# Attention with a gated feed-forward: another order of work at the end of the program

**Profiler page.** The page is one execution under the profiler, slowest core; times in us unless marked ns, Lnnn a source line. Parts: engine busy times, 40 slices in busy tenths (PEclk is TensorE's granted clock), DMA queues, the critical chain, the costliest instruction groups (busy, mean ns, idle before and its releaser), DMA issues.

```text
span 542.6 us, 10244 instructions
## 1 busy us (share of the span) xinstructions
PE 513.1 (95%) x3658; PEld 179.8 (33%) x3658; DVE 331.4 (61%) x921; ACT 505.4 (93%) x573; POOL 61.0 (11%) x181
## 2 busy tenths in 40 slices
PE   8888999999999999999999999999999999899993
PEld 5422333333333333333233333333232233222321
DVE  5786864777767688667877688655736520315022
ACT  1789999999999999999999999999999999999991
POOL 4300001200401010011301010000400000000000
PEclk9989999999999999999999999999999999999996
DMA  8065300012452012030342212020241300000000
GB/s 232 7 218 192 116 21 2 21 70 87 137 194 78 21 40 98 21 118 1 92 143 72 85 40 98 22 108 10 59 176 60 116 21 21 21 0 21 1 2 22
DMA packets 27577, 38.78 MB, mean 71 GB/s; under 512 B 2434, under 2 KB 11523, under 8 KB 27523
## 3 DMA queue, kind: packets, MB, share of 16 engines
q1 hardware_dynamic: 25936, 36.97, 20.6%
q10 hardware_dynamic: 1586, 1.13, 0.7%
HBM read 19.21 MB, written 18.87 MB: 70 GB/s over the span
## 4 chain that ended last, share of the span: by engine, by line
PE 39%; ACT 30%; issue 21%; DVE 7%; DVEq 1%; ACTq 0%; DMA 0%
ACT probs L967 28%; PE heads_o L840 18%; PE scores L823 8%; PE misc L685 4%; PE misc L694 3%; PE misc L652 1%; PE scores L767 1%; PE misc L700 1%; DVE post_room L1244 1%; DVE full L1088 1%; ACT tanh_y L902 1%; DVE tanh_gate L1191 1%; DVE gate L1198 1%; DVE joined_x L1249 1%; DVE post_room L1238 1%
## 5 line engine op out<-in xcount | busy, mean ns | idle before, releaser
L967 ACT ACTIVATE probs<-scores 128x1024 f32<-128x1024 f32 x512 | 481.5, 1043 | 10.1 <-PE scores L823 5.9
L840 PE MATMUL heads_o<-probs,v_ring 128*32 128x512 f32 x2048 | 273.6, 606 | 8.3 <-ACT probs L967 5.6
L823 PE MATMUL scores<-q_ring,k_ring 32*128 32x512 f32 x1024 | 130.1, 497 | 5.8 <-ACT probs L967 4.8
L823 PEld LDWEIGHTS scores<-q_ring,k_ring 32*128 32x128 f32 x1024 | 49.2, 181 | 221.0 <-ACT probs L967 179.1
L840 PEld LDWEIGHTS heads_o<-probs,v_ring 128*32 128x32 f32 x2048 | 41.1, 108 | 56.8 <-ACT probs L967 29.3
L1223 DVE STREAM_TRANSPOSE heads_t<-heads_o 128x512 f32<-128x512 f32 x32 | 23.0, 717 | 55.1 <-PE heads_o L840 54.9
L685 PE MATMUL misc<-w_ffn,gate 128*128 128x128 f32 x192 | 40.0, 312 | 0.7 <-DVE gate L1198 0.7
L652 PE MATMUL misc<-wqkv,xT_ring 128*128 128x128 f32 (+1 forms) x146 | 33.9, 323 | 0.8 <-DVEq L1094 0.8
L578 POOL COPY v_ring<-v_all 128x32 f32<-128x32 f32 x128 | 24.9, 248 | 70.0 <-PE heads_o L840 60.8
L685 PEld LDWEIGHTS misc<-w_ffn,gate 128*128 128x128 f32 x192 | 26.6, 189 | 18.0 <-issue 16.9
L1088 DVE STREAM_TRANSPOSE full<-b_sq 32x128 f32<-32x128 f32 x96 | 29.0, 303 | 1.9 <-POOL b_sq L572 0.2
(11 more groups left out here) (141 smaller groups left out, 315.2 us busy)
## 6 DMA issues: line engine op xcount, KB each, us to landing
q_ring<-q_rows SPq DMA_DIRECT2D x31, 256.0 KB, 3.0
k_ring<-k_rows SPq DMA_DIRECT2D x30, 256.0 KB, 3.4
k_rows<-a_parts SPq DMA_DIRECT2D x8, 512.0 KB, 3.9
q_rows<-a_parts SPq DMA_DIRECT2D x8, 512.0 KB, 3.9
k_rows<-b_parts SPq DMA_DIRECT2D x8, 512.0 KB, 3.4
q_rows<-b_parts SPq DMA_DIRECT2D x8, 512.0 KB, 3.8
x_all<-in_x SPq DMA_DIRECT2D x8, 256.0 KB, 6.5
out<-joined_x SPq DMA_DIRECT2D x8, 256.0 KB, 2.3
```

The source lines that it names most:

```text
L823: last = nc.tensor.matmul(scores[:, (g + j // 2) % SRING, j % 2, :], k_ring[rows, q, t * P:(t + 1) * P].bitcast(F32R), q_ring[rows, q, :]. ...
L840: last = nc.tensor.matmul(heads_o[j * VW:(j + 1) * VW, :], v_ring[:, q, t, j, :], probs[:, (2 * n + j // 2) % PRING, j % 2, :], start=t == ...
L967: nc.scalar.activation(probs[:, g % PRING, :, :], scores[:, (i * GROUPS + g) % SRING, :, :], ACT.Exp, scale=SCORE_SCALE).then_inc(probs_re ...
```

**Timings so far.**

| what | before |
|---|---|
| median of three runs | 545.87 us |
| the profiled execution, its time | 544.42 us |
| its span | 542.6 us |
| TensorE busy | 513.1 us (95%) |
| ScalarE busy | 505.4 us (93%) |
| VectorE busy | 331.4 us (61%) |
| mean granted TensorE clock | 0.989 |

**Task.**

```python
xn = layernorm(x)                                   # x: 4 x 1024 x 128, f32
qkv = xn @ Wqkv.T + bqkv                            # 16 heads of 8
q, k = rms_norm(q, qn_w), rms_norm(k, kn_w)
o = softmax(q @ k.T / sqrt(8)) @ v                  # per head
s = o @ Wproj.T + bproj
h = silu(xn @ w_gate.T / 127) * (xn @ w_up.T / 127) # 384 hidden, int32 weights
g = silu(h @ w_down.T / 127)
out = x + s * g
```

**Modification.** The last unit leaves the shared functions. VectorE transposes its attention tile by tile, releasing TensorE for each; TensorE first issues eight small matmuls on the identity into a bank that nothing reads, and then projects each tile into a bank of its own. Bias times gate plus x is computed into `joined_x` at step 30 of the last unit, ahead of the last heads; after each projection two VectorE operations on 128x128 complete the tile. The store goes out in two halves, and SyncE reads the flag before them instead of after them.

```diff
+        def flag_of(engine):
             engine.wait_ge(flag_ready, 1)
-            flag = engine.value_load(unsafe[0:1, 0:1], min_val=0, max_val=1)
+            return engine.value_load(unsafe[0:1, 0:1], min_val=0, max_val=1)
+
+        def general_path(engine, run, flag=None):
+            flag = flag_of(engine) if flag is None else flag
...
             run_bodies(body)
-            store_out(UNITS - 1)
-            sp.wait_ge(out_stored, (UNITS + 1) * 16)
             sp.wait_ge(k_stored, UNITS * K_STORED)
             sp.wait_ge(q_stored, UNITS * Q_STORED)
-            general_path(sp, run_general)
+            flag = flag_of(sp)
+            for h in range(2):
+                some = slice(h * T // 2, (h + 1) * T // 2)
+                sp.wait_ge(out_ready, UNITS - 1 + some.stop)
+                sp.dma_start(out_v[UNITS - 1][:, some, :], joined_x[:, some, :]).then_inc(out_stored, 16)
+            sp.wait_ge(out_stored, (UNITS + 2) * 16)
+            general_path(sp, run_general, flag)
...
             weigh_v(STEPS - 1, UNITS - 1)
+            keep_warm(8, banks[:, 4, :])
             for t in range(T):
-                piece_of("proj", 0, t, UNITS, LAST_JOBS)
+                pe.wait_ge(attn_ready, UNITS + t)
+                nc.tensor.matmul(banks[:, t, 0:D], attnT[:, t * P:(t + 1) * P], wproj[:], start=True, stop=True
+                                 ).then_inc(last_proj, 1)
...
+            last_tiles = slice((UNITS - 1) * T, UNITS * T)
+
+            def last_rest():
+
+                dve.wait_ge(out_stored, UNITS * 16)
+                nc.vector.scalar_tensor_tensor(joined_x[:], g2_all[:, last_tiles, :], 0.5,
+                                               bproj_b[:].unsqueeze(1).broadcast_to([P, T, D]), ALU.mult, ALU.mult)
+                dve.drain()
+                nc.vector.tensor_tensor(joined_x[:], joined_x[:], x_all[:, last_tiles, :], ALU.add)
+                dve.drain()
+
+            def last_heads():
+
+                dve.wait_ge(probs_used, UNITS * STEPS)
+                heads_apart().then_inc(o_free, 1)
+                over_sums(slice((QUADS - 1) * HD, QUADS * HD))
+                for t in range(T):
+                    tile = attn[:, t * T:(t + 1) * T, :].rearrange("p b c -> p (b c)")
+                    nc.vector.transpose(attnT[:, t * P:(t + 1) * P], tile).then_inc(attn_ready, 1)
+
+            def last_join(t):
+
+                dve.wait_ge(last_proj, t + 1)
+                nc.vector.scalar_tensor_tensor(joined_t[:, t, :], banks[:, t, 0:D], 0.5, g2_all[:, (UNITS - 1) * T + t, :],
+                                               ALU.mult, ALU.mult)
+                dve.drain()
+                nc.vector.tensor_tensor(joined_x[:, t, :], joined_x[:, t, :], joined_t[:, t, :], ALU.add
+                                        ).then_inc(out_ready, 1)
...
                     if i == UNITS - 1 and n == LAST_G2_STEP:
                         gate_of_y(i)
+                        last_rest()
...
             run_bodies(body)
-            take_heads(QUADS - 1, UNITS - 1)
-            join(UNITS, LAST_JOBS)
+            last_heads()
+            for t in range(T):
+                last_join(t)
             general_path(dve, run_general)
```

More of the change, by code:

```diff
@@ L161, in plan_of @@
     return FIRST_PLAN if i == 0 else SECOND_PLAN if i == 1 else PREP_PLAN
-LAST_JOBS = Jobs([("proj", 0)], sum(len(plan_of(i).jobs) for i in range(UNITS)))
 def attention_ffn(nc, x, WqkvT, bqkv, WprojT, bproj, qn_w, kn_w, w_gateT, w_upT, w_downT, out, force_general=False):
@@ L303, in attention_ffn @@
         attn_ready = sem("attn_ready")
+        last_proj = sem("last_proj")
         norm_loaded = sem("norm_loaded")
@@ L396, in run_bodies @@
                 body(i, plan_of(i), jobs_of(i))
-        def general_path(engine, run):
+        def flag_of(engine):
             engine.wait_ge(flag_ready, 1)
-            flag = engine.value_load(unsafe[0:1, 0:1], min_val=0, max_val=1)
+            return engine.value_load(unsafe[0:1, 0:1], min_val=0, max_val=1)
+        def general_path(engine, run, flag=None):
+            flag = flag_of(engine) if flag is None else flag
             with engine.If(flag > 0):
```

**Outcome.** Run time stayed within half a per cent, down by 0.49%.

The changed kernel takes 543.15 us (median of six runs, 541.3 to 543.9), the kernel before 545.71 us (median of six, three more than the 545.87 us above rests on; 544.92 to 545.93). The ratio is 0.9951 with a 95% interval of 0.9935 to 0.9967: faster by 2.6 us.

The account below looks back on a forecast made before the run. Only the tail, a serial chain of VectorE, TensorE, VectorE and a store, could move, with VectorE setting the pace from 534.95; savings of 1.2 + 0.8 + 0.1 = 2.1 us gave 543.8 us, range 543.1 to 544.5.

Parts of the forecast that it names:

- the work ahead of the last heads costs nothing: Step 30 of the last unit: adding bias and x ahead hides in idle time, where VectorE waits anyway.
- the eight warming matmuls take about 1.8 us and hold the clock: TensorE before the last projection: 16 records, 532.2 to 534.0, done as the first tile is ready; clock should still be full.
- The strongest way to a slower kernel: Tail: clock falls before warming, matmuls take about 4 us, joins end 539.6, half store lands slower; 546.3 us; chance of slower 0.02.
- VectorE sets the pace once the transposes are done: Tail from 534.95: two VectorE passes of 0.29 us and a drain per tile, about 0.69 us, four times, to 537.7.
- the store would end 0.1 us sooner for its half size: Last half store: lands about 2.4 us after leaving, much as the whole one did; 0.1 us saved for the smaller store.
- 0.8 us of the flag's read would go: After the last store lands: SyncE no longer loads the flag (0.48 us); 0.8 of 1.2 us to the span's end goes.
- the predicted 2.1 us: Tail's total saving: 1.2 us from the earlier last store, 0.8 us from the flag, 0.1 us for the smaller store.

**Why the prediction was right in direction and too small in size.**

**The main cause.** The change saved 2.6 us (545.71 to 543.15 us), of which the traces show 2.3 us behind the start of the last heads (10.4 to 8.1 us). Three parts make it, of about the same size, each measured in one execution of a kernel that differs in it alone. The projection runs at full clock: with only the eight warming matmuls added to the kernel before, it took 1.13 us instead of 2.05 us, and the joins ended 0.92 us earlier. How much of this the matmuls are worth in other executions is open: the projection ran at a granted clock of 1.00 in all five profiles with them, and in one of the three without. One VectorE pass of 0.69 us and its drain left the tail: with only the addition of bias and x moved ahead, the joins also ended 0.92 us earlier, 0.13 us of it by a slightly quicker projection. And SyncE's read of the flag left the end: read behind the stores again, it stood between the landing and the branch for 0.9 us (540.8 to 541.7). The order tile by tile adds 0.17 us (joins of 4.75 us against 4.92 us with everything whole), and the store in halves showed no gain. The three parts, 0.92 + 0.79 + 0.9 = 2.6 us, and the 0.17 us of the tiles make 2.8 us; in the profiled execution the last half store took some of that back: it was waited for 2.4 us, the whole one before 1.9 us.

**That the work ahead of the last heads costs nothing: right.** The two operations added there end at 531.12 us, and VectorE then waits 2.32 us for TensorE.

**That the eight warming matmuls take about 1.8 us and hold the clock: right in the main.** Their 16 records span 2.05 us, which delays nothing: the first tile's projection begins 1.87 us after the last heads, with them and without them. It runs at a granted clock of 1.00, which is 2.4 GHz. The strongest way to a slower kernel, a clock that falls before they have run, did not occur in any profile with them. But they are not what holds it in every execution: with the warming taken out of the changed kernel the clock stayed full through 1.9 us of idle time and the projection behind it. In the two kernels that kept the tiles whole and had no warming, the fall came at different moments: about 1.5 us into an idle stretch of 2.4 us in the kernel before, and only as the projection began, behind an idle stretch of the same length, with the addition of bias and x moved alone. The page "TensorE: Matmul & The Clock Gate" of the Trainium skill (Part 1: The HAM clock gate) says that the window of the monitor behind the clock runs freely and does not restart with the kernel, so that one kernel can meet it at different phases; the differing falls here agree with it.

**That VectorE sets the pace once the transposes are done: right, but the pace was mis-sized, and this is the step that failed.** The prediction priced a transpose of one tile at 0.3 us and the join of one tile at 0.69 us, from the 0.29 us of one 128x128 operation, two of them and a drain for a join, and so had the joins end 5.5 us after the last heads begin, a saving of 1.2 us. Measured were 0.22 us for a transpose (0.89 us for four, each 0.27 to 0.31 us long but begun some 0.2 us apart), 0.57 us for a join, 4.75 us in all, and a saving of 1.94 us. The price of an operation was right, 0.28 to 0.29 us; laying them end to end was wrong. Operations that need nothing of each other, with no drain between them, overlapped: the chain of waits of the changed kernel shows that from one tile's second operation to the start of the next tile's second operation there are 0.57 us, made of 0.29 us of work, 0.20 us of VectorE's queue, which is the drain behind the next tile's first operation (536.41 to 536.69, begun while the work still ran), and 0.07 us of issue (start, length, what):

```profile
536.20 0.29 DVE joined_x L1295
536.49 0.20 DVEq L1294
536.69 0.07 issue
536.77 0.29 DVE joined_x L1295
```

Cutting an operation into four still costs: the eight small joins take 2.35 us where two whole ones take 1.46 us. The page "VectorE: DVE Perf Modes" of the Trainium skill says of this chip (in the section on the TRN2 errata) that of operations which read from SBUF a large one pays a fixed latency once, while many small ones pay it each; the 0.29 us of a quarter against the 0.69 us of the whole agree.

**That the store would end 0.1 us sooner for its half size: not borne out.** The second half was waited for 2.4 us, and 2.2 and 1.9 us in two other executions with halves; whole stores were waited for 1.8 to 2.0 us in five. Put back as one store, the kernel needed 2.65 us from the last join to the end of the span instead of 3.31 us, in one execution of each. The spread among the halves is as large as the difference, so that they cost time is not settled; that they save some, no run shows.

**That 0.8 us of the flag's read would go: right,** with 0.9 us by the trace.

The joins came out 0.75 us better than forecast and what follows them half a microsecond worse (3.3 us instead of 2.8 us), so the tail's 2.3 us lie close to the predicted 2.1 us because two errors nearly cancel, which is luck. The predicted time, 543.8 us, is 0.65 us above the measured 543.15 us, which stands at the lower edge of the range, 543.1 us; by the ratio of 0.9951 on 545.71 us it would be 543.04 us, just outside. The 0.3 us between the tail's 2.3 us and the 2.6 us of the medians are not traced. The landing of the last half varies by as much (2.4 us of waiting in the profiled execution, 1.9 and 2.2 us in two others with halves), and so does the stretch ahead of the tail; the interval of the ratio, 1.8 to 3.5 us, covers the 2.3 us.

**What to carry to other kernels.**

At the end of a program, where engines work one after the other, first take out what needs no late data (a pass over known operands, a flag) and keep TensorE's clock from falling across a wait; here these were worth 0.8 to 0.9 us each, the clock only in executions in which it would have fallen. Cutting the chain into tiles so that it overlaps is worth the hidden time less the fixed price of the added operations: here 1.25 us of waiting was hidden for 1.1 us of added VectorE time, and 0.17 us was left. And in a forecast, lay operations of one engine end to end only where one needs the other's result: here the two operations of a tile, with a drain between them, began 0.36 us apart, and the next tile's first operation only 0.21 us after the second.

**What the runs showed of the hardware that was not expected.**

- Half the bytes did not land sooner: 128 KB in 1.9 to 2.4 us of SyncE's waiting, 256 KB in 1.8 to 2.0 us.
- The clock of an idle TensorE is not lost after a fixed idle time: it stayed at 1.00 through 1.9 us of idling and the projection behind it in one execution, and through 2.4 us of idling in another, and had fallen after about 1.5 us in the kernel before, so a single profile can't say whether warming is needed.
- Two VectorE operations of 128x128 that don't depend on each other began 0.21 us apart though each takes 0.28 to 0.29 us.
- With eight matmuls more in front of the last projection, TensorE's branch at the flag took 3.6 us instead of 0.46 us, and it is as long in every profile with these matmuls (3.3 to 4.3 us in five); in the changed kernel it ended just 0.1 us before SyncE's.
